# Expert indices taken ahead of the second softmax and read from one row per graph

**Profiler page.** The page is one execution under the profiler, slowest core; times in us unless marked ns, Lnnn a source line. Parts: engine busy times, 40 slices in busy tenths (PEclk is TensorE's granted clock), DMA queues, the critical chain, the costliest instruction groups (busy, mean ns, idle before and its releaser), DMA issues.

```text
span 278.9 us, 7330 instructions
## 1 busy us (share of the span) xinstructions
PE 252.9 (91%) x1784; PEld 212.7 (76%) x1785; DVE 206.7 (74%) x825; ACT 204.7 (73%) x658; POOL 202.6 (73%) x226
## 2 busy tenths in 40 slices
PE   8689999999999989997869999999999999999950
PEld 6367666666666666665745899999999999999950
DVE  3668999999999998888864566656656566666666
ACT  2468888888888888886322667888888888888891
POOL 4655687888787778863310145999999999999972
PEclk9999999999999999999978999999999999999995
DMA  6623324233141122274121333343535444545313
GB/s 195 192 76 83 91 75 150 80 115 112 53 146 47 55 76 75 75 239 140 39 76 38 115 118 116 116 145 126 160 121 162 133 155 133 159 147 160 102 38 113
DMA packets 41370, 31.72 MB, mean 114 GB/s; under 512 B 2683, under 2 KB 36822, under 8 KB 41350
## 3 DMA queue, kind: packets, MB, share of 16 engines
q1 hardware_dynamic: 41216, 31.31, 36.3%
q0 software_dynamic: 96, 0.20, 0.3%
q10 hardware_dynamic: 38, 0.01, 0.0%
HBM read 14.90 MB, written 4.23 MB: 69 GB/s over the span
## 4 chain that ended last, share of the span: by engine, by line
PE 51%; DVE 18%; POOL 8%; ACT 8%; issue 7%; DMA 4%; DVEq 1%; SPq 1%; POOLq 0%; ACTq 0%
PE bank_q L1125 5%; PE bank_p L1125 5%; PE bank_s L1136 5%; PE bank_t L1136 5%; PE bank_k L1125 5%; PE bank_v L1136 4%; PE bank_w L1136 4%; PE bank_y L1125 4%; DMA x_res<-in_x 3%; POOL xl L390 3%; ACT prob L503 3%; POOL xl L393 2%; PE bank_t L991 2%; PE bank_y L999 2%; PE bank_q L1045 2%
## 5 line engine op out<-in xcount | busy, mean ns | idle before, releaser
L390 POOL TENSOR_TENSOR xl<-x_res,neg_mean 128x512 f32<-128x512 f32 x15 | 18.8, 1251 | 20.6 <-DVE rstd L683 17.2
L463 POOL TENSOR_TENSOR xl_res<-xl_res,b2bc 128x512 f32<-128x512 f32 x15 | 19.1, 1275 | 14.8 <-DMA b2bc<-bias_scratch 14.8
L609 ACT ACTIVATE xl_res<-xl_res,neg_mr,rstd (+1 forms) x62 | 27.7, 514 | 2.6 <-DVE neg_mr L949 2.6
L503 ACT ACTIVATE prob<-score,neg_max 128x128 f32<-128x128 f32 x64 | 25.0, 411 | 1.2 <-DVE neg_max L700 1.2
L402 POOL TENSOR_TENSOR score<-score,neg_mask 128x512 f32<-128x512 f32 x15 | 19.4, 1290 | 8.8 <-DVE score L720 7.0
L601 ACT ACTIVATE hT<-bank_p,w_pick 128x128 f32<-128x128 f32 x64 | 18.3, 370 | 9.7 <-PE bank_p L1125 9.7
L601 ACT ACTIVATE hT<-bank_k,w_pick 128x128 f32<-128x128 f32 x64 | 18.2, 367 | 9.7 <-PE bank_k L1125 9.6
L601 ACT ACTIVATE hT<-bank_q,w_pick 128x128 f32<-128x128 f32 x64 | 18.3, 373 | 8.3 <-PE bank_q L1125 8.3
L895 DVE SCALAR_TENSOR_TENSOR xl_res<-bank_v,w_bc,xl_res 128x128 f32<-128x128 f32 x32 | 10.8, 336 | 17.0 <-PE bank_v L1136 17.0
L431 POOL TENSOR_TENSOR x_res<-x_res,beta_bc 128x512 f32<-128x512 f32 x16 | 20.4, 1274 | 4.1 <-DMA xl_res<-xl 4.1
L999 PEld LDWEIGHTS bank_y<-vw,probT 128*128 128x128 f32 x128 | 16.6, 192 | 8.6 <-issue 6.7
(11 more groups left out here) (146 smaller groups left out, 799.9 us busy)
## 6 DMA issues: line engine op xcount, KB each, us to landing
w_pick<-w_sb SPq DMA_DIRECT2D x62, 129.0 KB, 2.0
x_res<-in_x SPq DMA_DIRECT2D x16, 256.0 KB, 3.1
adj_sb<-in_adj SPq DMA_DIRECT2D x16, 256.0 KB, 2.9
xl_res<-xl SPq DMA_DIRECT2D x16, 256.0 KB, 2.4
b2bc<-bias_scratch SPq DMA_DIRECT2D x15, 256.0 KB, 3.5
out<-x_res SPq DMA_DIRECT2D x15, 256.0 KB, 3.4
w_sb<-in_L_ffn_W SPq DMA_DIRECT2D x1, 1024.0 KB, 5.7
out<-x_res SPq DMA_DIRECT2D x2, 128.0 KB, 1.8
```

The lines of the kernel that those rows point to most:

```text
L390: nc.gpsimd.tensor_tensor(by_graph(dst), by_graph(group(x_res, g)), each(neg_mean), ALU.add).then_inc(centred[ln], 1)
L463: nc.gpsimd.tensor_tensor(group(xl_res, g), group(xl_res, g), group(b2bc, g), ALU.add).then_inc(res_ready, 1)
L503: last = nc.scalar.activation(prob[:, j * P:(j + 1) * P], score[:, j * P:(j + 1) * P], ACT.Exp, bias=neg_max[:, par, j:j + 1], accum_out=d ...
L609: last = nc.scalar.activation(graph(xl_res, g * G + j), graph(xl_res, g * G + j), ACT.Identity, scale=rstd[:, at, j:j + 1], bias=neg_mr[:, ...
```

**Old kernel.**

- median of the timed runs: 284.78 us
- the profiled execution, by its own time: 280.72 us
- span of its trace: 278.9 us
- TensorE busy: 252.9 us, 91%
- VectorE / ScalarE / GpSimd busy: 206.7 / 204.7 / 202.6 us
- chain that ended last: TensorE 51%, VectorE 18%, GpSimd 8%, ScalarE 8%, issue 7%, DMA 4%
- one copy of an expert's first weights on VectorE (128x258), mean of 66: 313 ns
- one block of hidden or expert products in the steady stage, from the chain: 0.89 us

**Reference program.**

```python
logits = jnp.mean(x, axis=1) @ Wr + br                     
routing_weights = jax.nn.softmax(logits, axis=-1)
capacity = float(math.ceil(N * CAPACITY_FACTOR / E))
expected_loads = routing_weights.sum(axis=0) * (N / B)
scale = jnp.where(expected_loads > capacity, capacity / expected_loads, 1.0)
routing_weights = jax.nn.softmax(routing_weights * scale, axis=-1)
top_w, top_i = jax.lax.top_k(rw_tok, K)                    
top_w = jax.nn.softmax(top_w, axis=-1)
h = jax.nn.gelu(jnp.einsum('nd,edf->enf', xf, W1) + b1[:, None, :], approximate=False)
y = jnp.einsum('enf,efd->end', h, W2) + b2[:, None, :]
out = jnp.einsum('ne,end->nd', w_dense, y).reshape(B, S, D)
out = _layer_norm(out + x, gamma, beta)
```

**Change tried.** The top two experts are taken from the scaled routing weights instead of from their exponentials. The column sum on TensorE takes the unnormalised exponentials with the reciprocal row sums as its weights. The index tables have one row per graph (64 partitions by 2) instead of one partition by 128, so the spreading product for the indices is gone; each graph's pair is read from its own row, and since a row can't be chosen by a loop's register, the loops over groups on TensorE and SyncE are unrolled. The first three copies on VectorE stand among the arithmetic of the weights. On TensorE the first three blocks of hidden products stand ahead of the spreading of the weights, and the products that make the bias rows follow the fourth block. GpSimd starts its expert stage only after both index tables are written. Two of the warming groups are gone. SyncE's order is the same.

```diff
@@ -156,11 +156,11 @@
-        picked_diag = sb("picked_diag", [GRAPHS, 2 * TOP, GRAPHS])
+        picked_diag = sb("picked_diag", [GRAPHS, TOP, GRAPHS])
-        w1_at = sb("w1_at", [1, GRAPHS * TOP], I32)
-        w2_at = sb("w2_at", [1, GRAPHS * TOP], I32)
+        w1_at = sb("w1_at", [GRAPHS, TOP], I32)
+        w2_at = sb("w2_at", [GRAPHS, TOP], I32)
@@ -236,11 +236,13 @@
 
         def places(engine, table, first, graphs, stride):
 
-            at = table[0:1, bass.ds(first * TOP, graphs * TOP)]
-            _, values = nc.values_load_multi_w_load_instructions(
-                at, engines=[engine], min_val=0, max_val=(E - 1) * stride,
-                skip_runtime_bounds_check_because="top-2 of E experts")
-            return values
+            found = []
+            for b in range(first, first + graphs):
+                _, values = nc.values_load_multi_w_load_instructions(
+                    table[b:b + 1, 0:TOP], engines=[engine], min_val=0, max_val=(E - 1) * stride,
+                    skip_runtime_bounds_check_because="top-2 of E experts")
+                found += values
+            return found
 
         def by_graph(ap):
             return ap.rearrange("p (g n) -> p g n", g=G)
@@ -358,7 +360,8 @@
             sp.dma_start(bias2_dram, bias2[:, :]).then_inc(bias2_out, 16)
             sp.wait_ge(bias2_out, 16)
             load_bias2(1, 1)
-            run_steps(sp, group_step, 1, 6, GROUPS - 2, GROUPS - 1 + STORE_LAG)
+            for g in range(1, GROUPS - 1 + STORE_LAG):
+                group_step(0, g)
             for n in (1, 0):
                 lo = GRAPHS - G + n * G // 2
                 sp.wait_ge(last_final_ready, 2 - n)
@@ -475,6 +478,7 @@
                     add(g - 3)
 
             pool.wait_ge(late_w_in, 16 * 5)
+            pool.wait_ge(experts_ready, 2)
             for n in range(2):
                 pool.wait_ge(xl_saved[n], 16 * (GROUPS // 2))
             for g in range(GROUPS + 2):
@@ -581,12 +585,16 @@
             nc.scalar.activation(rt[:, 1, :], rt[:, 0, :], ACT.Exp, bias=r1[:, 0:1],
                                  accum_out=r1[:, 1:2]).then_inc(route_act, 1)
             keep_xlT(GROUPS - 1)
-            act.wait_ge(route_dve, 8)
+            act.wait_ge(route_dve, 7)
+            nc.scalar.activation(r1[:, 3:4], rt[:, 9, 0:1], ACT.Copy, scale=-1.0
+                                 ).then_inc(route_act, 1)
+            act.wait_ge(route_act, 2)
             nc.scalar.activation(rt[:, 5, :], rt[:, 4, :], ACT.Exp, bias=r1[:, 3:4],
-                                 accum_out=r1[:, 4:5]).then_inc(route_act, 1)
-            act.wait_ge(route_dve, 12)
-            nc.scalar.activation(r1[:, 7:8], r1[:, 6:7], ACT.Exp,
-                                 scale=r1[:, 5:6]).then_inc(route_act, 1)
+                                 accum_out=r1[:, 4:5])
+            nc.scalar.activation(r1[:, 6:7], rt[:, 9, 1:2], ACT.Exp, bias=r1[:, 3:4]
+                                 ).then_inc(route_act, 1)
+            act.wait_ge(route_dve, 11)
+            nc.scalar.activation(r1[:, 8:9], r1[:, 7:8], ACT.Exp).then_inc(route_act, 1)
 
             nc.scalar.preload_act_table(ACT.Gelu)
 
@@ -808,50 +816,17 @@
             then(vec.tensor_reduce(columns(0), rt[:, 0, :], AX.X, ALU.max, negate=True))
             dve.wait_ge(route_act, 1)
             then(vec.reciprocal(columns(2), columns(1)))
-            then(vec.tensor_scalar(rt[:, 2, :], rt[:, 1, :], columns(2), None, ALU.mult))
+            then(vec.tensor_scalar(rt[:, 2, :], rt[:, 1, :], columns(2), CAPACITY / NODES,
+                                   ALU.mult, ALU.mult))
             dve.wait_ge(route_pe, 2)
             then(vec.reciprocal(rt[:, 6, :], b_s[0:GRAPHS, E:2 * E]))
-
-            then(vec.tensor_scalar(rt[:, 7, :], rt[:, 6, :], CAPACITY / NODES, 1.0, ALU.mult,
-                                   ALU.min))
-            then(vec.tensor_tensor(rt[:, 4, :], rt[:, 2, :], rt[:, 7, :], ALU.mult))
-            then(vec.tensor_reduce(columns(3), rt[:, 4, :], AX.X, ALU.max, negate=True))
-            dve.wait_ge(route_act, 2)
-            then(vec.max(rt[:, 9, :], rt[:, 5, :]))
-            then(vec.max_index(top_at[:, :], rt[:, 9, :], rt[:, 5, :]), False)
-            then(vec.reciprocal(columns(5), columns(4)), False)
-            then(vec.tensor_tensor(columns(6), rt[:, 9, 1:2], rt[:, 9, 0:1], ALU.subtract))
-            then(vec.tensor_copy(picked[:, TOP:2 * TOP], top_at[:, 0:TOP]))
-            dve.wait_ge(const_ready, 2)
-            dve.wait_ge(ident_ready, 1)
-
-            def diagonal(lo):
-
-                return vec.tensor_tensor(
-                    picked_diag[:, lo:lo + TOP, :], repeat(ident[0:GRAPHS, 0:GRAPHS], TOP),
-                    picked[:, lo:lo + TOP].unsqueeze(2).broadcast_to([GRAPHS, TOP, GRAPHS]),
-                    ALU.mult)
-
-            then(diagonal(TOP), False)
-            dve.wait_ge(route_act, 3)
-            then(vec.tensor_scalar(columns(8), columns(7), 1.0, None, ALU.add))
-            then(vec.reciprocal(picked[:, 0:1], columns(8)))
-            dve.wait_ge(route_pe, 3)
+            then(vec.scalar_tensor_tensor(rt[:, 4, :], rt[:, 6, :], NODES / CAPACITY, rt[:, 2, :],
+                                          ALU.min, ALU.mult))
+            then(vec.max(rt[:, 9, :], rt[:, 4, :]))
+            then(vec.max_index(top_at[:, :], rt[:, 9, :], rt[:, 4, :]))
             for table, stride in ((w1_at, W1C), (w2_at, FC * D)):
-                vec.tensor_scalar(table[:, :].rearrange("p (b k) -> p b k", k=TOP),
-                                  b_w[0:1, 0:TOP * GRAPHS].rearrange("p (k b) -> p b k", k=TOP),
-                                  float(stride), None, ALU.mult).then_inc(experts_ready, 1)
-            then(vec.tensor_tensor(picked[:, 1:2], picked[:, 0:1], columns(7), ALU.mult))
-            then(diagonal(0), False)
-            for k in range(TOP):
-                then(vec.tensor_scalar(rt[:, 10 + k, :], iota_e[:, :], picked[:, TOP + k:TOP + k + 1],
-                                       picked[:, k:k + 1], ALU.is_equal, ALU.mult))
-            then(vec.tensor_tensor(rt[:, 12, :], rt[:, 10, :], rt[:, 11, :], ALU.add), False)
-            dve.wait_ge(route_pe, 4)
-            vec.tensor_copy(w_bc[:, :, :], b_t[:, 0:TOP * GRAPHS]
-                            .rearrange("p (k b) -> p k b", k=TOP)).then_inc(experts_ready, 1)
-            dve.wait_ge(route_pe, 5)
-            vec.tensor_copy(denseT[:, :], b_s[0:E, 0:GRAPHS]).then_inc(route_dve, 1)
+                vec.tensor_scalar(table[:, :], top_at[:, 0:TOP], float(stride), None, ALU.mult
+                                  ).then_inc(experts_ready, 1)
             dve.wait_ge(w1_in, 16)
             dve.wait_ge(cols_ready, 2)
 
@@ -865,17 +840,41 @@
                                     w1_sb[:, bass.ds(at[k], W1C)]
                                     ).then_inc(w1_picked, 1)
 
-            at = pick_places(0, G - 1)
-            pick(0, 0, at)
-            dve.wait_ge(route_pe, 6)
-            vec.tensor_copy(bias2[:, :], b_y[0:GRAPHS, 0:D]).then_inc(bias2_ready, 1)
+            dve.wait_ge(experts_ready, 1)
+            pick(0, 0, pick_places(0, 1))
+            then(vec.tensor_copy(picked[:, TOP:2 * TOP], top_at[:, 0:TOP]), False)
+            dve.wait_ge(route_act, 3)
+            then(vec.reciprocal(columns(5), columns(4)))
+            then(vec.scalar_tensor_tensor(columns(7), columns(6), -1.0, columns(5), ALU.add,
+                                          ALU.mult), False)
+            pick(0, 1, pick_places(1, 1))
+            dve.wait_ge(route_act, 4)
+            then(vec.tensor_scalar(columns(9), columns(8), 1.0, None, ALU.add))
+            then(vec.reciprocal(picked[:, 0:1], columns(9)))
+            then(vec.tensor_tensor(picked[:, 1:2], picked[:, 0:1], columns(8), ALU.mult))
+            dve.wait_ge(const_ready, 2)
+            dve.wait_ge(ident_ready, 1)
+            then(vec.tensor_tensor(
+                picked_diag[:, :, :], repeat(ident[0:GRAPHS, 0:GRAPHS], TOP),
+                picked[:, 0:TOP].unsqueeze(2).broadcast_to([GRAPHS, TOP, GRAPHS]), ALU.mult), False)
+            for k in range(TOP):
+                then(vec.tensor_scalar(rt[:, 10 + k, :], iota_e[:, :], picked[:, TOP + k:TOP + k + 1],
+                                       picked[:, k:k + 1], ALU.is_equal, ALU.mult), k == 1)
+            then(vec.tensor_tensor(rt[:, 12, :], rt[:, 10, :], rt[:, 11, :], ALU.add), False)
+            pick(0, 2, pick_places(2, 1))
+            dve.wait_ge(route_pe, 3)
+            vec.tensor_copy(w_bc[:, :, :], b_t[:, 0:TOP * GRAPHS]
+                            .rearrange("p (k b) -> p k b", k=TOP)).then_inc(experts_ready, 1)
+            dve.wait_ge(route_pe, 4)
+            then(vec.tensor_copy(denseT[:, :], b_s[0:E, 0:GRAPHS]), False)
+            dve.wait_ge(route_pe, 5)
+            vec.tensor_copy(bias2[:, :], b_t[0:GRAPHS, TOP * GRAPHS:TOP * GRAPHS + D]
+                            ).then_inc(bias2_ready, 1)
```

(84 more changed lines are left out.)

**Estimate beforehand.** The prediction took the start of TensorE's gapless expert stage, set by the bias-row store and weight copy, to bound the kernel. The earlier choice only lengthened idle time; the later store summed to plus 1.2 us: 286.0 us, range 282.5 to 289.2.

**After the run.** Change in run time: +6.0%.

| | before | after |
|---|---|---|
| median of the timed runs | 283.9 us (4 runs, 282.7 to 286.5) | 301.18 us (4 runs, 300.5 to 301.8) |
| ratio | | 1.0595, 95% interval 1.0511 to 1.0679 |
| span of the profiled execution | 278.9 us | 299.7 us |
| TensorE busy | 252.9 us, 91% | 258.0 us, 86% |
| first hidden product of group 1, from the router's product on | 17.8 us | 19.4 us |

The account below looks back on a forecast made before the run.

Parts of the forecast that it names:

- the end is set by when that stretch starts: Steady expert stage: TensorE works without a gap from 159.62 to 264.6 us, so its start sets the kernel's end.
- Reads were priced on VectorE alone: Copies among the weight arithmetic: VectorE's register reads cost about 0.24 us a value, 1.44 us for six.
- The earlier choice of experts: Between graph layer and expert stage: index tables stand at about 144.9 us instead of 149.7.
- where the prediction had put it: TensorE ahead of group 1: the same six blocks are done, so the early start only makes a longer idle time.
- The delay of that product: Group 1's first hidden product: bias rows ready at 154.6, store 1.2 us later, so 159.62 becomes 160.8 us.
- the estimated time: VectorE's third pair of copies at 150.4 us; TensorE's work through the fourth hidden product, 0.9 us a block, to 153.9.
- The clock: TensorE ahead of group 1: idle time halves the clock; some 4.3 us at half speed cost 2.2 more, 288.2 us.
- the likeliest case: Whole kernel: plus 1.2 us from the later start, half clock left out; chance of within 1% 0.55.
- the forecast of 286.0 us: Whole kernel: predicted time, range 282.5 to 289.2 us; faster 0.15, within 1% 0.55, slower 0.30.

**Why the prediction was wrong.**

The main cause of the slowdown, 301.18 us against 283.9 us, is four register reads in a row on TensorE's sequencer at the start of every group. Since the index table now has one row per graph, the eight places of a group, two for each of four graphs, are no longer read with one instruction; the helper makes four reads of two values each. On TensorE a read of two values took 0.55 us (the median), one of eight values 0.59 to 1.15 us. The four take 2.3 to 3.2 us. The sequencer comes to them while some 2 us of work, two blocks of 0.89 us and the end of a third, still stand in TensorE's queue, and what outlasts those is idle time: a hole, mostly of about 1 us, in front of each group's first product, a period of 8.25 and not 7.16 us, 14.1 us over 13 periods. With one read in their place, from a row that two small DMAs make once, and all else as changed, the time was 285.5 us, 2.7 us and not 17.3 above the kernel before. The kernel before with nothing but its one read split into four took 309.97 us against 282.81. The same four reads, spread to one ahead of each graph's products, took 285.59 us.

The step of the prediction that failed is that the steady expert stage was taken as unchanged: "the end is set by when that stretch starts". The sum held no term for TensorE's own reads at the start of a group, though the diff rewrites the helper that all three engines use. Reads were priced on VectorE alone: 1.44 us for six values became 0.24 us a value, and by such a price eight values would cost the same in one read or in four. On TensorE this does not hold: eight values in one read took as little as 0.59 us, and in four reads 2.3 us or more. The Trainium skill, page "DMA: Bandwidth & Descriptors", section "Latency and other measured facts", gives a register read (`tensor_load`) a floor of about 600 ns; the traces come near it with 532 to 566 ns for most reads of two values and 588 to 612 for the shorter ones of eight, but the last read of the kernel before, of four values, took only 337 ns. With the page's figure, four reads against 2 us of queued work make an estimated hole of 0.4 us a group; the trace shows 0.35 to 0.42 us in the three groups in which no read took longer than 0.55 us, and 0.89 to 1.17 us in the ten in which one of the four took 0.98 to 1.17 us. Why one read so often took twice as long stays open.

The earlier choice of experts came as forecast. The tables were to stand 3.1 us after the router's product, and did. The gain went where the prediction had put it, into idle time: the first hidden product of group 1 waits for a DMA that SyncE issues only after the bias rows are stored, and those rows moved behind more work. The delay of that product was forecast as 1.2 us and measured as 1.6. The store itself began 1.8 us later: the third pair of weight copies ended some 0.25 us after the estimated time, and the hidden and expert blocks behind it took 1.09 to 1.16 us each and not 0.9, so that the fourth hidden block ended 0.7 us late. Of this, 0.3 us came back between the store and the product.

The clock was named as the strongest way to a slower end, at 2.2 us, and it came. After the change TensorE idles for about 4 us ahead of group 1, the granted clock is at 0.50 (1.2 GHz of 2.4) from 161.2 to 168.0 us, and the first three blocks take 5.0 us in place of 2.9. With one register read a group, and in that idle time nine products whose only use is to keep TensorE busy, the clock stayed at 1.00, the blocks took 2.9 us, and the ratio to the kernel before fell from 1.011 to 1.0027. This was a condition of its own that the likeliest case should have held, since the same prediction forecast the idle time that brings it. Without the four reads the time came near the forecast of 286.0 us, with 285.5 us, but that nearness is in part luck: it is 2.7 us above the kernel before, where the forecast had 1.2, and by the run with those nine products some 2.3 us of it are the clock that the sum left out.

Two rivals are out. One is that an unrolled loop brings its instructions too slowly: the unrolled loop on TensorE alone left the time at 0.9988 of the kernel before (0.9958 to 1.0017). The 2.48 us by which the graph layer ended later in the trace after the change are the other. They are not of the change: an execution of the kernel before with only that loop unrolled had 2.3 us of it too, and an execution of the changed kernel with its reads spread had 0.3 us.

**What to carry to other kernels.**

In these traces a read of registers from memory stands in the engine's own order, and it is free only as long as it ends before the engine's queue runs empty. When a table's layout changes, count how many read instructions a loop body gets and compare their time in a row with the work queued ahead; if they outlast it, read a long row at once or spread them among the work. Idle time that is laid to no releaser ("issue") in front of the same product in every turn is a sign to look at the sequencer's own instructions. A loop is no free cure: the kernel before, with its one read split into four inside the loop, had a period of 9.1 us, longer than the 8.25 us of the unrolled loop.

**What was not expected of the hardware.**

A register read cost TensorE nearly the same for eight values as for two (0.59 and 0.53 us at the shorter end), while VectorE's reads grew with their values: about 0.54 us for two, 0.96 us at the least for four, 1.44 us for six. The Trainium skill, page "Runtime: NRT & Kernel Launch", section "Instruction fetch mechanics", says of register loads from HBM that they take about 200 ns a register even in bulk. The tables here lie in SBUF; VectorE's 0.24 to 0.27 us a value come near that figure, TensorE's eight values in 0.59 us, 0.07 us a value, do not. Single reads of two values also took 1.0 to 1.2 us, about twice the usual, as the one of 1039 ns at 211 us, beside which VectorE had a read of 1124 ns; whether reads of several engines hold each other up was not tried.
